# An attention and mixture-of-experts kernel: experts three steps behind the scores, fills in the score banks, other routing weights, adds in pairs

**Trace summary.** The page is one execution under the profiler, slowest core; times in us unless marked ns, Lnnn a source line. Parts: engine busy times, 40 slices in busy tenths (PEclk is TensorE's granted clock), DMA queues, the critical chain, the costliest instruction groups (busy, mean ns, idle before and its releaser), DMA issues.

```text
span 131.5 us, 2301 instructions
## 1 busy us (share of the span) xinstructions
PE 114.0 (87%) x680; PEld 92.2 (70%) x680; DVE 101.9 (77%) x294; ACT 89.2 (68%) x260; POOL 88.5 (67%) x88
## 2 busy tenths in 40 slices
PE   6955999799896779969998997899799789959991
PEld 6945999697674568838894794589479557836581
DVE  0469178988697894799598997999799799439982
ACT  4154556974667976798478767965996698469560
POOL 8303008755924999279927987798699779969980
PEclk9998699999999999999999999999999999999999
DMA  3999920000000000000000000000000000000000
GB/s 96 288 371 403 417 95 0 0 0 5 0 2 0 2 0 0 5 20 0 0 0 20 0 5 5 22 0 0 20 0 0 0 20 7 0 20 0 2 20 20
DMA packets 3756, 6.14 MB, mean 47 GB/s; under 512 B 672, under 2 KB 1952, under 8 KB 3744
## 3 DMA queue, kind: packets, MB, share of 16 engines
q1 hardware_dynamic: 3600, 5.74, 12.4%
q10 hardware_dynamic: 144, 0.26, 0.5%
HBM read 5.47 MB, written 0.52 MB: 46 GB/s over the span
## 4 chain that ended last, share of the span: by engine, by line
POOL 43%; PE 23%; DVE 14%; issue 9%; DMA 4%; ACT 4%; SPq 1%; POOLq 0%; DVEq 0%; ACTq 0%
POOL pacc L995 23%; POOL prob L973 9%; DVE psum_h L584 5%; DMA wq_sb<-in_wqT 4%; PE slot_ps L372 3%; POOL pfold L1003 3%; POOL rstd L979 3%; PE slot_ps L447 3%; POOL psum L1007 2%; PE slot_ps L385 2%; PE slot_ps L449 2%; PE slot_ps L448 2%; ACT vt_bd L866 2%; POOL we_lo L968 2%; PE slot_ps L360 2%
## 5 line engine op out<-in xcount | busy, mean ns | idle before, releaser
L847 ACT ACTIVATE abuf_sb<-slot_ps,wt 128x128 f32<-128x128 f32 x156 | 45.4, 383 | 5.5 <-PE slot_ps L449 5.1
L447 PE MATMUL slot_ps<-we_hi,xt_hi 128*128 128x512 f32 x64 | 28.7, 448 | 1.2 <-ACT abuf_sb L847 0.8
L995 POOL TENSOR_TENSOR pacc<-pacc,abuf_sb 128x512 f32<-128x512 f32 x21 | 26.9, 1283 | 3.0
L449 PE MATMUL slot_ps<-we_hi,xt_lo 128*128 128x512 f32 x64 | 25.3, 395 | 0.0
L448 PE MATMUL slot_ps<-we_lo,xt_hi 128*128 128x512 f32 x64 | 25.3, 395 | 0.0
L681 DVE SCALAR_TENSOR_TENSOR acc<-slot_ps,wt,acc 128x128 f32<-128x128 f32 x84 | 23.2, 342 | 0.6 <-PE slot_ps L449 0.5
L973 POOL TENSOR_TENSOR prob<-prob,rsum_h 128x1024 f32<-128x1024 f32 x8 | 15.6, 1944 | 3.9 <-DVE rsum_h L590 3.9
L447 PEld LDWEIGHTS slot_ps<-we_hi,xt_hi 128*128 128x128 f32 x64 | 12.4, 194 | 5.9 <-DVE acc L681 2.8
L422 PEld LDWEIGHTS misc_ps<-u_sb,at 128*128 128x128 f32 x128 | 15.3, 191 | 1.4 <-ACT at L799 1.0
L422 PE MATMUL misc_ps<-u_sb,at 128*128 128x128 f32 x128 | 15.8, 277 | 0.2 <-DVE wt L650 0.2
L968 POOL TENSOR_TENSOR we_lo<-we_sb,we_hi 128x1024 fp32r<-128x1024 f32 x4 | 9.8, 2462 | 8.5 <-DVE we_hi L712 8.5
(11 more groups left out here) (77 smaller groups left out, 203.2 us busy)
## 6 DMA issues: line engine op xcount, KB each, us to landing
we_sb<-in_we SPq DMA_DIRECT2D x4, 512.0 KB, 8.2
wq_sb<-in_wqT SPq DMA_DIRECT2D x2, 256.0 KB, 4.7
x<-in_xT SPq DMA_DIRECT2D x2, 256.0 KB, 6.9
x_in<-in_x SPq DMA_DIRECT2D x2, 256.0 KB, 7.1
wv_sb<-in_wv SPq DMA_DIRECT2D x1, 512.0 KB, 7.5
wo_sb<-in_wo SPq DMA_DIRECT2D x1, 512.0 KB, 8.2
out<-x_in SPq DMA_DIRECT2D x8, 64.0 KB, 1.6
wk_sb<-in_wk ACTq DMA_DIRECT2D x1, 256.0 KB, 3.5
```

Source lines behind the costliest of these rows:

```text
L447: nc.tensor.matmul(o, xt_hi[:, j % 2, :], we_hi[:, w], start=True, stop=False)
L449: nc.tensor.matmul(o, xt_lo[:, j % 2, :], we_hi[:, w], start=False, stop=True).then_inc(ffn_ready, 1)
L847: ins = nc.scalar.activation(abuf[n % len(abuf)][:, q * D:(q + 1) * D], bank_of(("F", j, c))[:, q * D:(q + 1) * D], ACT.Copy, scale=wt[:, ...
L995: nc.gpsimd.tensor_tensor(pacc[:, (m + 1) % 2, :], before, abuf[n % len(abuf)], ALU.add).then_inc(pool_added, 1)
```

**Starting point.**

| what | value |
|---|---|
| time, median of 3 runs | 133.24 us (133.0 to 133.34) |
| the profiled execution's own time | 133.3 us |
| its span in the trace | 131.5 us |
| PE busy | 114.0 us (87%) |
| DVE busy | 101.9 us (77%) |
| ACT busy | 89.2 us (68%) |
| POOL busy | 88.5 us (67%) |
| a POOL add of a bank (L995) | 1283 ns, x21, and 1288 ns, x8 |
| POOL's normalising of a tile (L973) | 1944 ns, x8 |
| a comparison that marks places on DVE (L635) | 690 ns, x16 |

**Reference program.**

```python
    def _L0_xattn_ref(x, context, Wq, Wk, Wv, Wo):
        ...
        q = (x @ Wq).reshape(B, N, HEADS, DIM_HEAD)
        k = (context @ Wk).reshape(B, M, HEADS, DIM_HEAD)
        v = (context @ Wv).reshape(B, M, HEADS, DIM_HEAD)
        sim = jnp.einsum('bihd,bjhd->bhij', q, k) * SCALE
        attn = jax.nn.softmax(sim, axis=-1)
        out = jnp.einsum('bhij,bjhd->bihd', attn, v)
        out = out.reshape(B, N, INNER)
        return out @ Wo

    def _L0_ffn_ref(x, router_w, expert_weights):
        ...
        logits = jnp.einsum('bsh,eh->bse', x, router_w)
        rw = jax.nn.softmax(logits, axis=-1).reshape(T, E)
        x_flat = x.reshape(T, H)
        vals, idx = jax.lax.top_k(rw, TOP_K)
        w_masked = jnp.zeros_like(rw).at[jnp.arange(T)[:, None], idx].set(vals)

        def body(acc, we):
            w_e, W_e = we
            return (acc + x_flat * w_e[:, None] @ W_e, None)
        out_flat, _ = jax.lax.scan(body, jnp.zeros((T, H), dtype=x.dtype), (w_masked.T, expert_weights))
        return out_flat.reshape(B, S, H)
    x = x + _L0_xattn_ref(_layernorm(x, axis=-1), ctx_1024, L0_xattn_Wq, L0_xattn_Wk, L0_xattn_Wv, L0_xattn_Wo)
    x = x + _L0_ffn_ref(_layernorm(x, axis=-1), L0_ffn_router_w, L0_ffn_expert_weights)
```

**Modification.** All orders of the four engines are new. The scores of tile 3 now come ahead of the first experts, and in the loop PE computes in step i the scores of tile i, `attend` and the router of tile i-2 and the experts of tile i-3. U of the batches 2 and 3 is computed in the two banks of the scores, between the scores of tiles 3 and 4, and takes no slots. Every fill has semaphores of its own in place of three counters. The exponentials of the logits no longer go to PSUM for the weights: ACT takes the exponential of the top two, DVE scales them, and DVE compares with an `iota` that lies in PSUM and multiplies at once; a reduction gives the weights, and the sum of masks is gone. POOL adds a tile's five banks in pairs with three sums in flight, and folds once instead of twice, so that the merge adds two halves at once. DVE's banks of a tile are 3, 6 and 7 instead of 2, 6 and 7, except for the last tile.

The diff, cut to its core (the lists of the beginning of DVE and ACT and the renamed semaphores are left out):

```diff
@@ -42,7 +42,7 @@
 
 def dve_chunks(j):
 
-    return (2, 6, 7) if j < NT - 1 else (1, 3, 5, 7)
+    return (3, 6, 7) if j < NT - 1 else (1, 3, 5, 7)
 
 
...
@@ -74,36 +70,15 @@
 
 
 JOBS = [job for step in (
-    of_k(0), of_g(0), of_v(0), of_u(0), of_k(2), of_v(2), of_u(1), of_g(2),
-    of_f(0, 0, 1, 2, 3, 4, 5, 6, 7), of_u(2),
-    of_f(1, 0, 1, 2, 3, 4, 5, 6, 7), of_u(3),
-    *(of_f(j, 0, 1, 2, 3, 4, 5, 6, 7) for j in range(2, NT))) for job in step]
+    of_k(0), of_g(0, 0), of_g(0, 1), of_v(0),
+    [("U", 0, 1)], [("U", 1, 1)], [("K", 2, 0)], [("K", 2, 1)], [("U", 0, 0)], [("V", 2, 1)], of_g(2, 1),
+    [("V", 2, 0)], [("U", 1, 0)], of_g(2, 0), of_f(0, 0, 1, 2, 3, 4, 5, 6, 7),
+    *(of_f(j, 0, 1, 2, 3, 4, 5, 6, 7) for j in range(1, NT))) for job in step]
+
+IN_SIM = {("U", 2, 0): 4, ("U", 2, 1): 4, ("U", 3, 0): 4, ("U", 3, 1): 4}
 TURNS = [(j, c) for j in range(NT) for c in range(EC)]
 PLACE = {job: n for n, job in enumerate(JOBS)}
-FILLS = [job for job in JOBS if job[0] != "F"]
-
...
         abuf = [abuf_sb[:, n, :] for n in range(ABUFS)]
-        pacc = sb("pacc", [P, 2, BANK])
+        pacc = sb("pacc", [P, 3, BANK])
         pfold = sb("pfold", [P, 2 * D])
         psum2 = sb("psum2", [P, 2, D])
         o_sb = x_in
...
         def bank_of(job):
+            if job in IN_SIM:
+                return sim[:, job[2] * BANK:(job[2] + 1) * BANK]
             return slot_ps[PLACE[job] % FB]
 
...
             def fill_u(b, half):
-                take(("U", b, half))
-                v = FILLS.index(("V", b // 2 * 2, half)) + 1
-                pe.wait_ge(fill_act, act_fills(v))
+                job = ("U", b, half)
+                if job in IN_SIM:
+                    pe.wait_ge(shifted, IN_SIM[job])
+                    if b == 3 and IN_SIM[job] == IN_SIM["U", 2, half]:
+                        pe.wait_ge(copied["U", 2, half], 1)
+                else:
+                    take(job)
+                pe.wait_ge(copied["V", b // 2 * 2, half], 1)
                 if b == 0:
                     pe.wait_ge(ld["wo"], 16)
-                ps = bank_of(("U", b, half))
+                ps = bank_of(job)
                 for q in range(4):
                     c = 4 * half + q
                     mm = nc.tensor.matmul(ps[:, q * P:(q + 1) * P], vt_bd[:, c, b, :], wo_sb[:, c, :],
                                           start=True, stop=True)
-                mm.then_inc(fill_ready, 1)
+                mm.then_inc(filled[job], 1)
 
...
             def scores(i, s):
                 b = i // TB
                 if i and s == 0:
                     pe.wait_ge(shifted, i)
-                if i % TB == 0 and s == 0:
-                    pe.wait_ge(fill_dve, dve_fills(filled("G", b)))
+                if i == 0 and s == 0:
+                    pe.wait_ge(rested["G", 0, 1, 1], 1)
+                if i == 2 * TB and s == 0:
+                    pe.wait_ge(rested["G", 2, 0, 1], 1)
+                if i == 4 and s == 0:
+                    pe.wait_ge(copied["U", 3, 0], 1)
+                    pe.wait_ge(copied["U", 3, 1], 1)
                 if i % 4 == 0 and s == 0:
                     pe.wait_ge(xin_lo_ready, i // 4 + 1)
...
@@ -462,71 +452,70 @@
             pe.wait_ge(zeros_ready, 1)
             for _ in range(WARM_UP):
                 nc.tensor.matmul(slot_ps[0][:, 0:P], zeros[:, :], zeros[:, :], start=True, stop=True)
-            fill_k(0, 0)
-            fill_k(0, 1)
-            fill_g(0, 0)
-            fill_g(0, 1)
-            fill_v(0, 0)
-            fill_v(0, 1)
+            for half in range(2):
+                fill_k(0, half)
+            for half in range(2):
+                fill_g(0, half)
+            for half in range(2):
+                fill_v(0, half)
             scores(0, 0)
             scores(0, 1)
-            fill_u(0, 0)
             fill_u(0, 1)
+            fill_u(1, 1)
             fill_k(2, 0)
+            fill_k(2, 1)
             scores(1, 0)
             scores(1, 1)
-            fill_k(2, 1)
-            fill_v(2, 0)
+            fill_u(0, 0)
             fill_v(2, 1)
+            fill_g(2, 1)
             turn_attn(0, 0)
-            fill_u(1, 0)
-            turn_attn(0, 1)
-            fill_u(1, 1)
-            attend(0)
-            fill_g(2, 0)
             scores(2, 0)
             scores(2, 1)
-            fill_g(2, 1)
+            turn_attn(0, 1)
+            fill_v(2, 0)
+            attend(0)
+            turn_attn(1, 0)
+            scores(3, 0)
+            scores(3, 1)
+            turn_attn(1, 1)
+            fill_u(1, 0)
             turn_xn(0)
-
-            turn_attn(1, 0)
-            ffn(0, 0)
+            fill_g(2, 0)
             router(0)
-            turn_attn(1, 1)
-            ffn(0, 1, 2)
-            attend(1)
-            ffn(0, 3, 4)
-            turn_xn(1)
-            ffn(0, 5)
-            router(1)
-            ffn(0, 6, 7)
-            turn_attn(2, 0)
+            ffn(0, 0, 1)
             fill_u(2, 0)
             fill_u(2, 1)
-
-            for i, tile0, tile1 in steps(3):
+            attend(1)
+            ffn(0, 2, 3, 4, 5)
+            fill_u(3, 0)
+            turn_xn(1)
+            fill_u(3, 1)
+            ffn(0, 6)
+            router(1)
+            turn_attn(2, 0)
+            ffn(0, 7)
+
+            for i, tile0, tile1, tile2 in steps(4):
+                ffn(i - 3, 0)
+                if tile2:
+                    turn_attn(i - 2, 1)
+                ffn(i - 3, 1, 2)
+                if tile2:
+                    attend(i - 2)
+                ffn(i - 3, 3)
                 if tile0:
                     scores(i, 0)
+                    scores(i, 1)
+                ffn(i - 3, 4)
+                if tile2:
+                    turn_xn(i - 2)
+                ffn(i - 3, 5, 6)
                 if tile1:
-                    turn_attn(i - 1, 1)
-                if tile0:
-                    scores(i, 1)
-                ffn(i - 2, 0)
-                if tile1:
-                    attend(i - 1)
-                ffn(i - 2, 1, 2, 3)
-                if tile1:
-                    turn_xn(i - 1)
-                ffn(i - 2, 4)
-                if tile1:
-                    router(i - 1)
-                ffn(i - 2, 5, 6)
-                if tile0:
-                    turn_attn(i, 0)
-                ffn(i - 2, 7)
-                if i == 3:
-                    fill_u(3, 0)
-                    fill_u(3, 1)
+                    turn_attn(i - 1, 0)
+                if tile2:
+                    router(i - 2)
+                ffn(i - 3, 7)
             sum_banks()
 
...
-            def mark_places(i):
-
-                dve.wait_ge(idx_done, i + 1)
-                for n in range(2):
-                    nc.vector.tensor_scalar(places[:, i % 2, :, n], iota[:, :], idx8[:, i % 2, n:n + 1], None,
-                                            ALU.is_equal).then_inc(places_done, 1)
-                dve.wait_ge(places_done, 2 * (i + 1))
-                nc.vector.tensor_reduce(m12[:, i % 2, :], places[:, i % 2, :, :], AX.X, ALU.add).then_inc(m12_done, 1)
-
             def weight_scale(i):
                 dve.wait_ge(el_ready, i + 1)
                 nc.vector.reciprocal(er[:, i % 2, :], es[:, i % 2, :]).then_inc(er_done, 1)
 
+            def place_weights(i):
+
+                p = i % 2
+                dve.wait_ge(er_done, i + 1)
+                dve.wait_ge(e12_ready, i + 1)
+                nc.vector.tensor_scalar(w12[:, p, :], e12[:, p, :], er[:, p, 0:1], None, ALU.mult).then_inc(w12_done, 1)
+                dve.wait_ge(w12_done, i + 1)
+                dve.wait_ge(idx_done, i + 1)
+                if i == 0:
+                    dve.wait_ge(iota_ready, 1)
+                for n in range(2):
+                    nc.vector.scalar_tensor_tensor(places[:, p, :, n], iota_ps, idx8[:, p, n:n + 1],
+                                                   w12[:, p, n:n + 1].broadcast_to([P, E]),
+                                                   ALU.is_equal, ALU.mult).then_inc(places_done, 1)
+
             def weights(i):
                 p = i % 2
-                dve.wait_ge(er_done, i + 1)
-                dve.wait_ge(m12_done, i + 1)
+                dve.wait_ge(places_done, 2 * (i + 1))
                 if i >= 2:
                     dve.wait_ge(act_weighed, in_act(EC * (i - 1)))
-                nc.vector.scalar_tensor_tensor(wt[:, p, :], el_ps, er[:, p, 0:1], m12[:, p, :],
-                                               ALU.mult, ALU.mult).then_inc(w_ready, 1)
-
...
-            for i, tile0, tile1 in steps():
+            fill("G", 2, 0, 1)
+            rest_x(1)
+            sum_of(2)
+            residual(1)
+            stats_2(1)
+            aggregate_2(1)
+            variance_2(1)
+            weigh(0, 3, 0, 1)
+            shift_2(1)
+            sum_inverse(2)
+            variance_1(1)
+            weigh(0, 3, 2, 3)
+            rest_xt(1)
+            weigh(0, 6, 0, 1, 2, 3)
+            top_values(1)
+            minus_top(1)
```

(340 more changed lines are left out.)

70 lines of the change are left out of this document (35 added, 35 removed).

**After the run.** The edit saved 8.3% of the run time.

The changed kernel took 122.51 us, median of 4 runs (121.58 to 122.69), against 133.29 us for the kernel before (133.0 to 133.87). The ratio is 0.9172, with an interval of 0.9116 to 0.9228: 10.8 us less, where 5 us had been forecast.

What follows compares the result with a forecast made beforehand. The prediction took a POOL-DVE loop through the norm to bound the steady step, then PE's list. Steady steps giving 3 us and early steps 2 to 3 us, with a later expert start, summed to about 5 us less: 128.3 us, range 124.5 to 132.3.

Steps and rivals of the forecast that it cites:

- What closes the step is a loop between POOL and DVE: Steady 11.7 us step: POOL's four adds delay the norm, DVE's sum of exponentials awaits it, POOL's normalising awaits the sum.
- Comparing against PSUM at once should save DVE a few tenths of a microsecond a tile: DVE's routing-weight comparisons: reading PSUM was to save a few tenths of a microsecond per tile.
- Full steps of about 11.0 us: Steady part, 68.9 to 115.1 us: steps of 11.0 instead of 11.7 us, PE's list about 10.7 us, giving 3 us.
- The two early steps lose 2 to 3 us: Two long steps before 68.9 us, where POOL's expert-weight rests and U's fills collide: 2 to 3 us less.
- The experts begin 1 to 3 us later: Experts' start, 34.7 us before: 1 to 3 us later behind tile 3's scores, most of that work only moved.
- The tail stays: From the last norm at 115.1 us: bound by weighing the last tile's banks, so no change.

**Why the prediction was right in its direction and wrong in its size.**

The main cause of the 10.8 us that the runs show is that two rounds of nearly the same length, which both had to be shortened, bounded the steady step of 11.7 us: DVE's own list at 11.7 us, of which 1.42 us went to two comparisons that one of POOL's adds held up, and POOL's round through the norm and the softmax's sum at about 11.1 us. The change moves the sum out from behind the norm and lets the comparisons read PSUM, and the step falls to 10.3 to 10.4 us. With the old routing weights put back alone the step was 11.5 us and the kernel took 127.8 us (ratio 0.962, 0.947 to 0.976); with the sum put back behind the norm alone it was 11.4 us and 127.4 us (0.956, 0.947 to 0.965); with neither put back the kernel takes 122.5 us (0.917). The new weights in the old orders gained nothing (1.002, 0.993 to 1.012), because there DVE waited 0.78 us a step for ACT's exponential in place of the comparisons; in the new orders DVE weighs banks in that time. So about half of the gain is there only when weights and orders change together. Whether iota in PSUM alone would have gained in the old orders is not shown. By the traces 4.8 us of the gain lie in the steady steps and 6.4 us in the two early ones, where the same two undoings cost 1.5 and 1.6 us and the banks of U's fills about 2.4 us; what is left there has no cause shown.

- **"What closes the step is a loop between POOL and DVE": the step of the prediction that failed first.** POOL's adds were said to hold the norm back, and the norm the softmax's sum. But POOL stood idle for 0.61 us ahead of the norm, so this loop had slack, and DVE's list closed the step, with 0.66 us of waiting for the norm in it. With the old weights, loosening the loop shortened the steady step by 0.2 us, from 11.7 to 11.5 us. The loop was the next limit: with the sum back behind the norm POOL no longer waits there, and the step is 11.4 us. DVE's list was seen only as a busy share, 10.9 of 12 us, and the chain of waits named POOL.
- **"Comparing against PSUM at once should save DVE a few tenths of a microsecond a tile": mis-sized.** The pair of comparisons took 1.42 us in a steady step before and 0.41 us after. With all of the old arithmetic and the new orders, iota in SBUF gave 127.8 us and a step of 11.5 us, iota in PSUM 119.3 us and a step of 10.2 us. Not the masks or the number of instructions counted, but where the comparisons read.
- **Full steps of about 11.0 us, since PE's list was put at 10.7 us: too long.** They take 10.3 to 10.4 us, with PE busy 11.8 to 11.9 of 12 us, which is about 10.2 us a step. The estimate of PE's list was about 0.5 us too long, and 0.3 us was added for stalls that did not come. From the norm of tile 3 on, the steps gave 4.8 us instead of 3 us.
- **The two early steps lose 2 to 3 us: they lost 6.4 us,** from 14.0 and 13.8 us to 11.0 and 10.4 us. This is the largest miss in the sum, 3.4 to 4.4 us. U's fills of batch 2 went ahead of these steps and those of batch 3 into the first of them, into banks that no expert waits for; with these fills in the experts' slots the kernel took 124.9 us, 2.4 us more. With the old weights put back the two steps took 22.8 us instead of 21.4 us. How the rest divides, between the fills' place, POOL's rest of the last expert weights (2.36 us in the first of these steps before) and the other orders, was not tried.
- **The experts begin 1 to 3 us later: wrong.** They begin at 34.6 us, as before (34.7 us), though the scores of tile 3 now come first: PE waits less ahead of them. The norm of tile 1 does come later, by 1.6 us; the sum had put the late start at next to nothing.
- **The tail stays: nearly.** From the last norm to the end of the span it is 15.3 us against 16.4 us. POOL's adds in pairs were not tried alone.

**What to carry to other kernels.**

When an in-order engine's list is nearly as long as the step, read that list instruction by instruction, with its waits, before believing a chain that names another engine: several loops can be nearly equally long, and shortening one alone then gives only the little by which it was the longest. If the engine that the chain names still waits for its input once in every step, as POOL did for 0.61 us ahead of the norm, the loop through it has slack. Before moving work out of a list, ask which wait it covered. Look there for tiny instructions with a mean far above their shortest one, and ask what runs beside them. A small constant that DVE reads in every step beside a busy POOL may be better off in PSUM.

**What the runs showed of the hardware.**

DVE is VectorE and POOL is GpSimd. A DVE comparison over 128x32 elements that reads and writes SBUF alone took 230 ns at its shortest and 1328 ns at its longest in the kernel before, while POOL's adds of 1283 ns ran; each of those that took over 1000 ns ended 0.04 us behind the end of an add. Reading iota from PSUM it took 247 ns on average (233 to 254 ns), beside the same adds. A product of the same size with two inputs in SBUF took 0.54 us in a steady step beside the adds and 0.24 us with one of them in PSUM. The new weights have such a place too: the scaling of the top two, in SBUF, was held for 2.24 us once, for tile 0, while POOL computed the rests of the expert weights in 7.00 us without a break, and PE then waited 1.56 us for the weights.

The Trainium skill, "SBUF — State Buffer", section "Who interferes with whom", says that the vector engine and GpSimd share a pair of ports under an exclusive lock, which `tensor_scalar` in a two-port mode takes, and for which instructions with two SBUF inputs contend with a GpSimd instruction that reads SBUF, so that the later one blocks fully. The 1.60 against 0.41 us for the pair of comparisons and the 0.54 against 0.24 us for the product agree with that; which mode an instruction ran in, no trace here shows.

The old arithmetic with iota in PSUM, at 119.3 us, is below the change's own 122.5 us. The two were timed apart. Of the 4.1 us between their spans 1.8 us stands ahead of the first norm (31.20 us against 29.36 us), where the routing weights play no part yet and the clocks differ: in the profiled execution of the change PE was busy for 0.10 us of the 2 us from 8 us on, and from 12 to 14 us TensorE was granted 0.50 of its full clock, the lower of its two levels, while in that of the other kernel PE was busy for 1.51 us from 8 to 10 us and the clock stayed at 1.00. Another 1.35 us lies between the norms of tiles 0 and 1 (11.57 us against 10.22 us), the stretch in which PE waited 1.56 us behind the scaling; the copy of iota and the smaller differences of the steps were not tried alone.
